# A two-layer transformer block on one core: rotary k copied earlier, q taken from its bank, routing numbers kept by a transfer, and fewer shift transfers

### What is the reference?

```python
x = x + L0_attn(norm(x))                 # stage 0: 16 heads of 8, window of 64, causal
x = x + L0_xattn(norm(x), ctx, ctx)      # stage 1: cross attention
x = x + L0_ffn(norm(x))                  # stage 2: causal attention on h = norm(x) (with h added back),
                                         #          then 16 experts, two for each token, limited places
x = x + L1_attn(norm(x))                 # stage 3: causal attention with rotary q and k
x = x + L1_xattn(norm(x), ctx, ctx, m)   # stage 4: cross attention with a key mask
x = x + L1_ffn(norm(x))                  # 8 experts, two for each token
# rotary: rot(t) = t * cos + swap(t) * sin      (swap exchanges neighbours, sign in sin)
# L0_ffn returns hidden + experts(norm(hidden)), hidden = h + attention(norm(h)); so x + hidden + experts
```

### What was edited?

It has five parts. (1) In stage 3 ACT copies k and its swapped form out of `in_bank` ahead of the second exponential. (2) q is no longer copied by ACT to `raw`: DVE multiplies it with the rotary table as it lies in `in_bank`, and PE's transposes wait for that product and for the k copy, no longer for q_bf and q_rows. (3) The routing numbers go to `kept` by one transfer of SP for each item, in place of two POOL copies; DVE writes the chosen experts' numbers into `r_row`, and its wait on the POOL copies is gone. (4) `x_all + h_all` leaves POOL's stage-2 body; DVE does it in four pieces among the experts of layer 0, after `weights_of_choices`. (5) The `shift` layout puts the two halves of a head side by side, so that one transfer fills both: four transfers an item in stages 2 and 3 and five in stage 0, in place of six.

```diff
 # SP
-                            upto = 31 if STAGES[cn]["mask"] == "window" and quad.stop == S else 32
-                            sp.dma_start(shift[63:128:64, cp, 0, :, quad.start:quad.start + upto], row[:, 0:upto]) \
-                                .then_inc(shift_in[cp], 16)
-                            if quad.start >= 64:
-                                sp.dma_start(shift[63:128:64, cp, 1, :, quad], row).then_inc(shift_in[cp], 16)
+                            low, high = shift[63:128:64, cp, :, 0, quad], shift[63:128:64, cp, :, 1, quad]
+                            if quad.start < 64:
+                                sp.dma_start(low, row).then_inc(shift_in[cp], 16)
+                            elif cn == 0 and quad.stop == S:
+                                sp.dma_start(low[:, :, 0:31], row[:, 0:31]).then_inc(shift_in[cp], 16)
+                                sp.dma_start(high, row).then_inc(shift_in[cp], 16)
+                            else:
+                                sp.dma_start(shift[63:128:64, cp, :, :, quad], row.unsqueeze(1).to_broadcast([H, 2, 32])) \
+                                    .then_inc(shift_in[cp], 16)
+                    if v is not None:
+                        apart(sp, (r_sum_done, vg + 1))
+                        sp.dma_start(kept[:, v, 0:CHOICE.start], r_row[:, (par - SEND) % 4, 0:CHOICE.start]).then_inc(r_kept[(par - SEND) % 4], 16)
 # PE
-                    if a is not None or u is not None or z is not None:
+                    if a is not None and STAGES[an]["rope"] and not (isinstance(a, int) and a == 0):
+                        after(pe, rawk_done, a)
+                        after(pe, qprod_done, a)
+                    elif a is not None or u is not None or z is not None:
                         after(pe, q_bf_done, ag if a is not None else everything)
                         after(pe, q_rows_done, ag if a is not None else everything)
 # ACT
-                    if k is not None:
+                    if k is not None and not (a is not None and STAGES[an]["rope"]):
                         exponential(kg, kp, 1)
...
                         if STAGES[an]["rope"]:
                             after(act, k_done, ag - 1)
-                            act.activation(raw[:, ap, 2:4, :],
+                            act.activation(raw[:, ap, :, :],
                                            in_bank[:, K_COLS.start:KSW_COLS.stop].rearrange("p (j s) -> p j s", s=S),
                                            ACT.Copy).then_inc(rawk_done, 1)
-                            after(act, qprod_done, a - 1)
-                            act.activation(raw[:, ap, 0:2, :],
-                                           in_bank[:, Q_COLS.start:QSW_COLS.stop].rearrange("p (j s) -> p j s", s=S),
-                                           ACT.Copy).then_inc(rawq_done, 1)
...
+                    if k is not None and a is not None and STAGES[an]["rope"]:
+                        exponential(kg, kp, 1)
 # DVE
-                        apart(dve, (r_top_done, wg + 1),
-                              (r_kept, wg - 1))
-                        dve.max_index(topi[:, wp, :], r_row[:, (par - PLACE) % 4, TOP], r_row[:, (par - PLACE) % 4, 0:E]).then_inc(r_topi_done, 1)
+                        apart(dve, (r_top_done, wg + 1))
+                        dve.max_index(r_row[:, (par - PLACE) % 4, TOPI].bitcast(U32), r_row[:, (par - PLACE) % 4, TOP], r_row[:, (par - PLACE) % 4, 0:E]).then_inc(r_topi_done, 1)
...
                     if a is not None and STAGES[an]["rope"]:
-                        after(dve, rawq_done, a + 1)
+                        after(dve, q_ps, ag + 1)
+                        after(dve, rawk_done, a + 1)
                         after(dve, qT_done, a - 1)
-                        dve.tensor_tensor(prod[:, ap, 0:2, :], raw[:, ap, 0:2, :], rope[:], ALU.mult) \
+                        dve.tensor_tensor(prod[:, ap, 0:2, :],
+                                          in_bank[:, Q_COLS.start:QSW_COLS.stop].rearrange("p (j s) -> p j s", s=S),
+                                          rope[:], ALU.mult) \
                             .then_inc(qprod_done, 1)
...
                         weights_of_choices(l)
+                        if l == 0:
+                            dve.wait_ge(resid_done, 3 * B)
+                            for c in range(4):
+                                of = slice(8 * c, 8 * c + 8)
+                                dve.tensor_tensor(x_all[:, of, :], x_all[:, of, :], h_all[:, of, :], ALU.add).then_inc(x_kept, 1)
 # POOL
-                    if x is not None and STAGES[xn_]["inner"]:
-                        apart(pool, (resid_done, xg + 1))
-                        pool.tensor_tensor(x_all[:, x, :], x_all[:, x, :], h_all[:, x, :], ALU.add).then_inc(x_kept, 1)
...
-                        pool.tensor_copy(kept[:, w, 0:CHOICE.start], r_row[:, (par - SEND) % 4, 0:CHOICE.start])
-                        pool.tensor_copy(kept[:, w, CHOICE], topi[:, wp, 0:2]).then_inc(r_kept, 1)
```

More of the change, by code:

```diff
@@ L134, in build @@
         ctxT = sb("ctxT", [128, 2, S])
-        raw = sb("raw", [128, 2, 4, S])
+        raw = sb("raw", [128, 2, 2, S])
         prod = sb("prod", [128, 2, 4, S])
@@ L216, in build @@
         scattered = [sem(f"scattered{p}") for p in range(2)]
+        r_kept = [sem(f"r_kept{p}") for p in range(4)]
         gathered = [[sem(f"gathered{l}_{p}") for p in range((2, 4)[l])] for l in range(2)]
@@ L315, in shift_read @@
             semaphore, count = shift_landed(n, b, p)
-            return semaphore, count - (96 if n in MASKED else 64)
+            return semaphore, count - (80 if n == 0 else 64)
         def start(eng):
@@ L536, in key_scores @@
                                 to = score[64 * half:64 * half + 64, 2 * pair + a, :].rearrange("p (h q) -> p h q", q=S)
-                                src = shift[rows, p, half, PER * pair:PER * pair + PER, :]
+                                src = shift[rows, p, PER * pair:PER * pair + PER, half, :]
                                 if st["mask"] == "window" and half == 0:
@@ L821, in body @@
                                            bias=col(COL_BK + an)).then_inc(k_done, 1)
-                            if u is not None:
-                                logits(ug, par)
-                            after(act, rowmax_ps, 2 * ag - 2)
-                            act.activation(q_bf[:, ap, :], in_bank[:, Q_COLS], ACT.Identity,
-                                           bias=col(COL_BQ + an)).then_inc(q_bf_done, 1)
-                    elif u is not None:
-                        logits(ug, par)
+                    if k is not None and a is not None and STAGES[an]["rope"]:
+                        exponential(kg, kp, 1)
+                    if u is not None:
+                        on, o, _, _ = router_item(segment, n_, t, par, ROUTER + 4)
+                        logits(u, ug, par, o, layer_of.get(on))
+                    if a is not None and not STAGES[an]["rope"]:
+                        after(act, rowmax_ps, 2 * ag - 2)
+                        act.activation(q_bf[:, ap, :], in_bank[:, Q_COLS], ACT.Identity,
+                                       bias=col(COL_BQ + an)).then_inc(q_bf_done, 1)
                     if e is not None:
@@ L1091, in weights_of_choices @@
                 m = MOE[l]
-                dve.wait_ge(r_kept, B * (l + 1))
+                for p in range(4):
+                    dve.wait_ge(r_kept[p], 16 * 8 * (l + 1))
                 top1, top2 = kept[:, :, TOP.start], kept[:, :, TOP.start + 1]
@@ L1098, in weights_of_choices @@
                 if l == 0:
+                    link(dve.tensor_copy(kept[:, :, CHOICE], kept[:, :, TOPI.start:CHOICE.start].bitcast(U32)))
                     link(dve.tensor_tensor(wide[:, 0], kept[:, :, LOGITS],
@@ L1287, in body, with normalise @@
                     wn, w, wg, wp = router_item(segment, n_, t, par, SEND)
-                    if e is not None or r is not None:
+                    def normalise():
                         slot = par % 2
@@ L1320, in body, with send @@
                                                ALU.mult, ALU.mult).then_inc(r_negmr_done, 1)
+                    def send():
+                        if isinstance(w, int) and w == 0 and wn == 2:
+                            pool.wait_ge(zero_in, 16 * N_ZERO)
+                        apart(pool, (r_sum_done, wg + 1))
+                        first = isinstance(w, int) and w < 2
+                        apart(pool, *([] if first and wn == 2 else
+                                      [(scattered[wp], (w // 2 + 16 * layer_of[wn]) * 32)]))
+                        pool.tensor_copy(dest[:, wp, :], r_row[:, (par - SEND) % 4, PLACES]).then_inc(r_dest_done, 1)
+                        apart(pool, (r_dest_done, wg + 1))
+                        for q in range(2):
+                            pool.indirect_dma_start(
+                                out=xin[layer_of[wn]],
```

(4 more changed lines are left out.)

63 lines of the change are left out of this document (26 added, 37 removed).

### Where does the old version spend its time?

One profiled execution on the slowest core, in us unless ns is written; L12 is line 12 of the kernel. 1 busy time (PEld: TensorE's weight loads), 2 busy tenths in 40 slices (PEclk: granted clock), 3 DMA queues, 4 the chain that ended last, 5 costly groups with the idle time before them and its releaser, 6 DMA issues. The chain is left out here.

```text
span 1545.0 us, 45789 instructions
## 1 busy us (share of the span) xinstructions
PE 1284.6 (83%) x13571; PEld 789.1 (51%) x13572; DVE 958.9 (62%) x2532; ACT 846.7 (55%) x1935; POOL 789.2 (51%) x1438
## 2 busy tenths in 40 slices
PE   4999998888998888369967888888988885699980
PEld 2555555555555554247754444444555553477760
DVE  4777777777788888332215777777788885211115
ACT  1666666666786776334423555555777773444430
POOL 3444444444467777705554434434477777255550
PEclk8999999999999999679987999999999997799995
DMA  3111124444211111146630000000011110455536
GB/s 118 48 42 49 42 68 115 104 105 106 70 32 39 36 40 38 33 128 188 180 90 15 19 15 18 18 18 11 16 31 30 30 30 29 110 154 153 153 100 168
DMA packets 109219, 107.73 MB, mean 70 GB/s; under 512 B 29300, under 2 KB 86772, under 8 KB 108980
## 3 DMA queue, kind: packets, MB, share of 16 engines
q1 hardware_dynamic: 99316, 87.17, 20.9%
q0 software_dynamic: 9088, 18.70, 3.5%
q10 hardware_dynamic: 704, 0.51, 0.1%
HBM read 54.60 MB, written 50.60 MB: 68 GB/s over the span
## 5 line engine op out<-in xcount | busy, mean ns | idle before, releaser
L925 DVE TENSOR_REDUCE negmax<-rowmax 128x8 bf16<-128x1024 f32 x320 | 391.5, 1223 | 100.0 <-PE rowmax L488 96.4
L739 ACT ACTIVATE probs<-score 128x1024 f32<-128x1024 f32 x320 | 327.8, 1024 | 84.0 <-PE score L488 83.4
L1274 POOL DMA_INDIRECT expert_out<-rows_out,out_row x156 | 151.0, 968 | 185.7 <-issue 127.9
L1334 POOL TENSOR_TENSOR k_masked<-kT,quad_head 128x512 bf16<-128x512 f32 x160 | 166.6, 1041 | 128.8 <-ACT kT L820 124.2
L873 ACT ACTIVATE hidden<-score,pack 128x512 f32<-128x512 f32 x156 | 106.3, 688 | 150.0 <-PE score L488 149.2
L488 PE MATMUL rowmax<-k_masked,q_bf 32*128 32x512 bf16 x640 | 126.2, 388 | 74.4 <-POOL k_masked L1334 42.2
L488 PE MATMUL out_bank<-probs,v_pair 128*32 128x128 f32 x5120 | 174.5, 277 | 6.0 <-issue 2.9
L488 PE MATMUL score<-q_rows,kT 32*128 32x512 f32 x1280 | 177.1, 622 | 0.0
L1297 POOL TENSOR_SCALAR vareps<-moments 128x1 f32<-128x1 f32 (+1 forms) x174 | 40.2, 231 | 247.0 <-DVE moments L994 229.1
L1362 POOL DMA_INDIRECT expert_in<-r_x,dest x128 | 132.7, 1036 | 55.8 <-issue 54.9
L488 PEld LDWEIGHTS out_bank<-probs,v_pair 128*32 128x32 f32 x5120 | 132.9, 110 | 34.0 <-issue 22.2
(11 more groups left out here) (175 smaller groups left out, 2430.9 us busy)
## 6 DMA issues: line engine op xcount, KB each, us to landing
expert_in<-hidden SPq DMA_DIRECT2D x32, 524.1 KB
tile_rows<-expert_in SPq DMA_DIRECT2D x55, 258.0 KB, 3.6
pack<-in_pack SPq DMA_DIRECT2D x39, 320.0 KB, 3.0
pack<-in_pack SPq DMA_DIRECT2D x39, 258.0 KB, 3.2
shift<-negmaxT SPq DMA_DIRECT2D x544, 1.0 KB
expert_in<-hidden SPq DMA_DIRECT2D x32, 258.0 KB
ctxT<-in_ctx SPq DMA_DIRECT2D x64, 64.0 KB, 2.9
shift_row<-negmaxT SPq DMA_DIRECT2D x256, 1.0 KB
```

What stands on the lines that cost most here:

```text
L739: act.activation(probs[:, kp, 2 * PER * pair:2 * PER * pair + 2 * PER, :].rearrange("p h q -> p (h q)"), score[:, 2 * pair:2 * pair + 2, : ...
L925: dve.tensor_reduce(of_pair, rowmax[:].rearrange("p b (h k) -> p b h k", k=S), X_AXIS, ALU.max, negate=True).then_inc(max_done, 1)
L1274: pool.indirect_dma_start(out=eout[l], out_offset=bass.IndirectOffsetOnAxis(ap=out_row[:, par, r:r + 1].bitcast(U32), axis=0), in_=rows_ou ...
L1334: pool.tensor_tensor(k_masked[:, ap], kT[:, a4, :].unsqueeze(1).to_broadcast([128, PER, S]), head_of_row, ALU.mult).then_inc(k_masked_done, 1)
```

### How long did it take before?

| | |
|---|---|
| device time, median of 3 runs | 1545.21 us (1543.85 to 1549.22) |
| the profiled execution's own time | 1546.83 us |
| its span (first to last instruction) | 1545.0 us |
| PE busy | 1284.6 us, 83% |
| DVE busy | 958.9 us, 62% |
| ACT busy | 846.7 us, 55% |
| POOL busy | 789.2 us, 51% |
| mean granted clock | 0.945 of full speed |

### What did the forecast say?

Bounds: a ring of latencies in stage 3, POOL's queue with DVE nearly full in stage 2, DVE in stage 4, PE in stage 0. Gains 23+8+2+8+2-5 = 38 us from the median of 1545.21 gave 1507 us, range 1496 to 1527.

### What happened to the run time?

Faster: a run takes 2.7% less time than it did.

The changed kernel takes **1505.43 us** (median of 4 runs, 1503.70 to 1505.90) against 1546.16 (4 runs beside it): ratio 0.9733, 95% interval 0.9713 to 0.9753. The profiled executions span 1503.2 and 1545.0 us. The 41.8 us between these spans can be laid out by DVE's negmaxT, which runs 160 times, 32 in each of the stages. I took the starts of numbers 1, 65, 96, 97, 128 and 160 from the trace of each kernel; a column runs from one of these to the next, and "rest" from number 160 to the end. The 32.6 to 33.7 us ahead of number 1 stand in the span only. One of the six runs with the sum in the wait was in the chip's slow state (1550.32 us at a mean clock of 0.899) and does not count in its ratio.

A forecast was written before the change was run, and what follows sets the result against it.

The forecast's parts named there:

- Stage 3, 23 us: Stage 3: k copy ahead and q from the bank cut the period from 7.98 to 7.2 us, gaining 23 us.
- qT's stand: Stage 3: qT stands still until POOL's product ends, making the DVE path 7.25 us in place of 6.97.
- the ring through DVE: Stage 3 cycle through DVE's q product and q_rows back to the projections: 6.97 us, or 7.25 if qT stands.
- the ring through k: Stage 3 cycle through k copy, POOL's product, k_masked, row score and projections: 8.01 us, falling to 6.96.
- The 0.35 us of the product's saving: Stage 3: DVE's q product takes 0.43 us reading the bank in place of 0.78 from SBUF.
- Shortening one alone would give little: Stage 3: two paths, POOL's product to k_masked and q copy to DVE's product, reach the row score nearly together.
- Stage 2, 8 us: Stage 2: removing POOL's sum and two copies saves 0.4 us for each of 20 periods, 8 us.
- DVE's floor: Stage 2: the period DVE alone allows, 6.71 us, or 6.77 with losses elsewhere.
- Stage 4, 2 us: Stage 4: POOL's 0.28 us is worth only 0.1 for each of 22 items, 2 us, as DVE hardly waits.
- The drains, 8 us: Two drains of eleven sends, paced by POOL: sends save 0.70 or 0.28 us each, 5.5 + 2.5 = 8 us.
- Experts, 5 us lost: Experts: DVE's four sums of x and h, 1.27 us each, lengthen PE's wait; a little over 5 us lost.
- rival 4: Stage 0: combined shift transfer lands later than two single ones, so the kernel ends slower; 1557 at 1.5 us late; chance 0.04.

The follow-up runs named there:

- the sum in the wait: Changed kernel with the four sums of x and h moved a few lines earlier, where DVE waits for ACT's exponential: 1501.65 us, ratio 0.9721.
- POOL relieved: Changed kernel with POOL's dest cast moved ahead of k_masked, the scatters staying in place: 1502.16 us, ratio 0.9720.
- both rope edits: Kernel before with only the k copy ahead of the second exponential and q read by DVE from its bank: 1522.20 us, ratio 0.9860.
- POOL behind qT: Changed kernel with POOL's product of raw k and rope waiting for DVE's qT: 1564.07 us in a single run.

### Why was the prediction right, point by point?

Forecast 1507, measured 1505.4; the sum of gains was 38, measured on the spans 41.8. The mechanism of the largest part held. That the total came so near is in part luck: stage 3, stage 2 and the experts together gave some 8 us more than foretold, and stage 4 and the drains 6 less; the rest is what one execution differs from another.

- **Stage 3, 23 us: 27.5.** Both rings and qT's stand are there. The period was put at 7.98 to 7.2; it went from 214.8/27 = 7.96 to 190.3/27 = 7.05 behind the fourth item (from the starts of negmaxT), and the four items ahead gave 3.0 us. For the ring through DVE the prediction had 0.55 + 3.45 + 2.97, and 3.25 for the last with the stand; measured are 0.65, 3.46 and 3.23 (903.14 to 903.79, 907.02 to 910.48, 903.79 to 907.02), each off by 0.1 or less. For the ring through k it had 3.40 and 3.56, and measured are 3.61 and 3.73. But the item shown is the longest of a pattern of four (7.34, 7.11, 7.05 and 6.99 between the ends of the projections). In the mean of 16 items the ring through k is 3.45 + 3.68, and the one through DVE 0.61 + 3.42 + 3.10, the last between the 2.97 without a stand and the 3.25 with the full one. Measured, both sums are the period itself, so they do not say which ring sets it; term by term it is the ring through DVE that came out as foretold in the item shown, and the ring through k that came out longer than its 6.96. What the prediction left out is `negmr`, which makes the k path of the item shown 0.2 longer and the mean one under 0.1.
- **One step had the right size for the wrong reason.** The 0.35 us of the product's saving were not owed to the bank's rate, since the product from SBUF also takes 0.43 alone; they were the time that it stood for POOL.
- **"Shortening one alone would give little"** is wrong both ways: the k copy alone loses 59.5 us in stage 3, through a late q copy, qT behind k_masked and then the clock, and q from the bank alone gains 15.1. The prediction had no term for the clock; the change did not need one, for it stayed at 1.00.
- **The rule behind qT.** The Trainium skill, "SBUF — State Buffer", section "Who interferes with whom", says that a DVE instruction with two SBUF inputs and a GpSimd one that reads SBUF exclude each other. The same page of the Trainium skill, section "Summary: rules for kernel authors", adds that the second one to issue blocks until the first has finished. The traces agree five times over: qT 0.29 alone, 0.54 behind the product, 1.01 behind k_masked; the product 0.91 beside POOL's; k_masked 1.37 behind q_rows.
- **Stage 2, 8 us: 9.2.** The period was put at 6.77 and the prediction divided it wrongly. POOL's sum gives 0.42 an item; POOL's copies give nothing, they lay in the 0.84 us before the scatter (202.1 us with them put back, 201.7 without). DVE's floor was put at 6.71; its negmaxT comes every 6.85 us, with POOL relieved too.
- **Stage 4, 2 us: none (206.1, 206.2).** Same step: the 0.28 was hidden. Its period was to fall to 6.65 us; negmaxT comes every 6.8 us in the steady items, before and after.
- **The drains, 8 us: about 3.6.** The step that failed here is "seven of them save 0.70 and four 0.28 ... eleven save 0.28". By the starts of dest seven sends behind stage 2 went from 39.1 to 36.1 us, the sum's 0.42 each, and all behind stage 4 from 47.8 to 47.1. DVE's wait of 2.83 us for POOL's copy is gone, and yet the sends come no closer than the sum's 0.42: it was not on the path.
- **Experts, 5 us lost: about 3.** PE's wait came out at 9.83 (10.3 foretold); about a third of the 4.5 us that it grew by was got back behind.
- **Transfers, 2 us: 2.1**, of which undoing them alone takes back 1.1, in a column with 1 us of noise. In stage 0 PE shows no wait on a shift landing from 60 to 210 us, so rival 4 did not come.

Left open: before with both rope edits has a stage 3 of 219.8 us, the changed kernel 216.3. Neither the shift transfers (216.0 without them) nor the transfer to kept (216.3) nor the sum's place (244.1 alone, as before) makes these 3.5 us. The traces show where they lie. In 16 steady items the period is 7.26 us in place of 7.12: POOL's negmr starts 0.54 us behind the projections' end in place of 0.43, its product 0.77 in place of 0.65, and qT takes 0.56 us in place of 0.46. Besides, two early items are 1.3 and 0.6 us longer, the first of them with the clock at 0.83. What makes negmr late is not known.

### What carries over to other kernels?

Before pricing the removal of a small instruction from a queue, look at what stands behind it: if the next one idles for a fixed time (0.84 us before the scatter here), the small one was free. In a ring with two nearly equal arms look at which instructions of DVE and POOL will stand beside each other in the new order; a shift of 0.4 us can put one behind a long one of the other engine. Moving an operand earlier helps only up to the next thing in the queue of the engine that reads it: look there too (here the norm's steps on POOL). And a step that lengthens PE's waits is not priced by its own time where the clock can fall.

### What did the runs show of the hardware?

- TensorE's granted clock can turn a small delay into a large one. In steady items of the kernel with only the k copy ahead PE waits 1.2 to 1.5 us ahead of its row score, the clock fell to a mean of 0.84, and an item took 10.2 us in place of 8.8 or 9.05. With waits of 1.3 to 1.8 (POOL behind qT) it fell to 0.88. In the kernels whose longest such wait is 0.6 us, before among them, it stayed at 1.00. The runs do not separate the length of the wait from that of the period. This is the larger part of why one piece of the change, alone, cost 62 us, where the whole won 41.
- The same multiplication of DVE took 0.43 us with no product of POOL beside it, 0.78 and 0.91 beside one; its bank form takes 0.42 in that company.
- Between a two-column cast of offsets and the indirect transfer that reads them POOL stands idle for 0.84 us; 0.28 us of other work fits in for nothing.
